# Cross-attention and mixture-of-experts layer: the head rebuilt, with query weights first, keys by contraction tile and value products turned round

## What was changed

The inputs are packed: tokens, identity and gate weights come in one transfer, then the query weights in two, then keys' weights and context together in one transfer per contraction tile of 128. All three key tiles are now split products, in the order contraction tile by contraction tile; q stays native. The Newton steps go to VectorE, in three batches (q; key tile 0; key tiles 1 and 2). The copy of the transposed tokens goes from VectorE to ScalarE. GpSimd writes its constants before the layer-norm power, not after. The first 12 attention steps run key tile by key tile over four head groups, the rest head group by head group. The value product has the probabilities stationary (128x100) and 17 value columns moving, and accumulates with tokens on the partitions: the copy and the transpose of each group are gone.

```diff
-            for k in range(KT):
-                sp.dma_start(c_t[:, k, :], ctx_t[:, k, :]).then_inc(c_in[k], 16)
-                sp.dma_start(w_k[:, k, :], w_kqv[0][:, k, :]).then_inc(wk_in[k], 16)
-                if k == 0:
-                    sp.dma_start(x_in_sb[:, :], x).then_inc(x_in, 16)
-                    sp.dma_start(id32[:, :], eye).then_inc(eye_in, 16)
...
+            sp.dma_start(head_sb[:, :], head).then_inc(head_in, 16)
+            for i in range(2):
+                ks = slice(i * KT // 2, (i + 1) * KT // 2)
+                sp.dma_start(w_q[:, ks, :], w_qv[0][:, ks, :]).then_inc(wq_in[i], 16)
             for k in range(KT):
+                sp.dma_start(ck[:, k, :], ck_in[:, k, :]).then_inc(ck_landed[k], 16)
...
-            layer_scale(rstd_xb, var_x, rstd_x)
             nc.gpsimd.memset(q_blk[:, :, :], 0.0).then_inc(consts, 1)
...
+            layer_scale(rstd_xb, var_x, rstd_x)
             layer_scale(rstd_hb, var_h, rstd_h)
...
+            def newton_steps(b):
...
+                nc.vector.tensor_tensor(nt[0][:, items, :], v, y, ALU.mult).then_inc(newton, 1)
+                dve.wait_ge(newton, done + 1)
+                nc.vector.scalar_tensor_tensor(nt[1][:, items, :], nt[0][:, items, :], -0.5, y, ALU.mult, ALU.mult).then_inc(newton, 1)
+                dve.wait_ge(newton, done + 2)
+                nc.vector.scalar_tensor_tensor(nt[2][:, items, :], nt[1][:, items, :], 1.5, y, ALU.add, ALU.mult).then_inc(newton, 1)
...
+            def project_k(k, t):
+                p = ITEMS.index(("k", t))
+                keys = slice(D + MT[t][0], D + MT[t][0] + MT[t][1])
+                pe.wait_ge(ck_lo_made, k + 1)
+                for n, (a, b) in enumerate(CASES):
+                    last = nc.tensor.matmul(projected(p), ck_parts[a][:, k, keys], ck_parts[b][:, k, 0:D],
+                                            start=(k == 0 and n == 0), stop=(k == KT - 1 and n == 2))
...
                 for i in range(GH):
-                    col = (g * GH + i) * HV
-                    last = nc.tensor.matmul(acc_bank[i * QUAD:(i + 1) * QUAD, (g + 1) % AB, 0:N], v_ext[0:rows, t, col:col + QUAD],
-                                            probs[s % PR][0:rows, i * N:(i + 1) * N], start=(t == 0), stop=(t == MTS - 1))
+                    col, at = (g * GH + i) * HV, ((g - first) * GH + i) * HV
+                    last = nc.tensor.matmul(o_sums(b)[:, at:at + HV], probs[s % PR][0:rows, i * N:(i + 1) * N],
+                                            v_ext[0:rows, t, col:col + HV], start=((g, t, i) == (first, 0, 0)),
+                                            stop=(t == MTS - 1), skip_group_check=True)
...
-            def turn(g):
...
-            keep_warm(7)
-
-            project_k(0, range(2))
+            keep_warm(16)
             pe.wait_ge(xn_made, 1)
...
-            project_k(0, range(2, KT))
             project_q()
-            project_k(2)
-            project_k(3)
+            for k in range(KT):
+                for t in range(MTS):
+                    project_k(k, t)
             pe.wait_ge(id16_made, 1)
             stack_transposes(0)
             project_v(0)
+            project_v(1)
             stack_transposes(1)
-            project_v(1, range(KT - 1))
+            project_v(2, range(KT // 2))
             pe.wait_ge(consts, CONSTS_V)
             scores(0)
             scores(1)
...
+            pe.wait_ge(o_normed, 2)
             keep_warm(8)
```

More of the change, by code:

```diff
@@ L20, with xattn_moe_program @@
 TOP_K = 6
+CONTEXT = 361
 GUESS_SCALE = -0.5 * math.log(2.0) / 2 ** 23
 GUESS_BIAS = 0.5 * math.log(2.0) * (127 - 0.043)
[L27 to L38, removed]
+def xattn_moe_program(nc, head, ck_in, w_qv, w_moe, out):
+    N, D = out.shape
+    _, KT, CW = ck_in.shape
+    M = CONTEXT
+    E = (head.shape[1] - D - P) // KT
     UNITS = w_moe.shape[0]
@@ L49, in xattn_moe_program @@
     GH = 4
-    QUAD = 32
     HG = H // GH
-    STEP = [(g, t) for t in range(2) for g in range(2)] + [(2, 0), (2, 1)] + [(g, 2) for g in range(3)]
-    STEP += [(g, t) for g in range(3, HG) for t in range(MTS)]
+    STEP = [(g, t) for t in range(MTS) for g in range(4)]
+    STEP += [(g, t) for g in range(4, HG) for t in range(MTS)]
     STEPS = len(STEP)
@@ L66, in xattn_moe_program @@
     RAW, RAW_LATER = 7, 2
+    RAW_CK, RAW_Q, RAW_V = 3, 5, 6
     RAW_ALL = RAW + RAW_LATER
     FIRST_LATER = 10
-    SLOT_ORDER = [2, 3, 0, 1, 4, 5]
+    SLOT_ORDER = [3, 4, 5, 0, 1, 2]
     SLOTS = len(SLOT_ORDER)
-    SLOT_K, SLOT_V = 0, 1
+    SLOT_Q, SLOTS_PROJ = 3, (4, 5)
     HI_ON_DVE = (0, 1, 2)
-    assert D == KT * P == CHUNK and MTS == 3 and UNITS * CHUNK == 3 * E * FE and FT == KT and GH * QUAD == P and HV <= QUAD
+    assert D == KT * P == CHUNK and MTS == 3 and UNITS * CHUNK == 3 * E * FE and FT == KT and 4 * GH * HV <= CHUNK
     order = []
@@ L108, in xattn_moe_program @@
         carrier = sb("carrier", [1, 1])
-        raw = [sb(f"raw{i}", [P, KT, CHUNK]) for i in range(RAW)]
-        parts = [[sb(f"w_hi{i}", [P, KT, CHUNK], F32R), sb(f"w_lo{i}", [P, KT, CHUNK], F32R)] for i in range(3)]
+        raw = [sb(f"raw{i}", [P, KT, CHUNK]) for i in range(RAW_CK)]
         staging = ExitStack()
         sb, _ = tensors(staging)
-        w_k, w_q, w_v = [sb(f"w_{n}", [P, KT, D]) for n in "kqv"]
+        ck = sb("ck", [P, KT, CW])
+        sb("ck_left", [P, 2 * KT * CHUNK - KT * CW])
+        w_q, w_v = sb("w_q", [P, KT, D]), sb("w_v", [P, KT, D])
         staging.close()
         sb, _ = tensors(ctx)
-        parts.append([sb("w_hi3", [P, KT, CHUNK], F32R), sb("w_lo3", [P, KT, CHUNK], F32R)])
+        raw += [sb(f"raw{i}", [P, KT, CHUNK]) for i in range(RAW_CK, RAW)]
+        split = ExitStack()
+        sb, _ = tensors(split)
+        wv_parts = [sb("wv_hi", [P, KT, D], F32R), sb("wv_lo", [P, KT, D], F32R)]
+        ck_parts = [sb("ck_hi", [P, KT, CW], F32R), sb("ck_lo", [P, KT, CW], F32R)]
+        split.close()
+        sb, _ = tensors(ctx)
+        parts = [[sb(f"w_hi{i}", [P, KT, CHUNK], F32R), sb(f"w_lo{i}", [P, KT, CHUNK], F32R)] for i in range(4)]
         probs = [sb(f"probs{i}", [P, GH * N]) for i in range(PR)]
@@ L133, in xattn_moe_program @@
         ms, guess, rinv = [sb(name, [P, len(ITEMS), H]) for name in ("ms", "guess", "rinv")]
-        nt = [sb(f"nt{i}", [P, H]) for i in range(3)]
+        nt = [sb(f"nt{i}", [P, len(ITEMS), H]) for i in range(3)]
         proj_bytes = nc.sbuf_base - proj_base
@@ L259, in v_product, with stack, out_group, o_sums @@
         def v_product(t):
-            bank = v_bank[:, t, :] if t < 2 else kq_bank[:, len(ITEMS) - 1, :]
+            bank = v_bank[:, t, :] if t < 2 else kq_bank[:, KQ_BANK[0], :]
             return bank[0:MT[t][1], :]
+        def stack(p):
+            return q_stack if ITEMS[p][0] == "q" else k_stack[ITEMS[p][1] % 2]
+        def out_group(g):
+            return [g in groups for groups in OUT_GROUPS].index(True)
+        def o_sums(b):
+            return (o_bank[0:N, 1, :], o_bank[0:N, 2, :], o_bank[0:N, 0, :], o_last[0:N, :])[b]
+        def projected(p):
+            return kq_bank[0:ROWS[p], KQ_BANK[p], :]
         def hi_count(u):
@@ L299, in _ @@
                     sp.wait_ge(scores_done, STEPS)
+                elif i == RAW_V:
+                    sp.wait_ge(wv_lo_made, 2)
+                elif i == RAW_Q:
+                    sp.wait_ge(kq_done, 1)
+                elif i >= RAW_CK:
+                    sp.wait_ge(ck_lo_made, KT)
                 sp.dma_start(raw[i][:, :, :], w_moe[3 * j + which]).then_inc(raw_in[i], 16)
@@ L331, in _ @@
             nc.gpsimd.memset(top_s[:, TOP_K + 1:8], -2.0).then_inc(consts, 1)
[L333 to L351, removed]
+            layer_scale(rstd_xb, var_x, rstd_x)
             layer_scale(rstd_hb, var_h, rstd_h)
-        CONSTS_SQ, CONSTS_Q, CONSTS_V, CONSTS_TOP = 5, 6, 8, 12
+        CONSTS_SQ, CONSTS_Q, CONSTS_V, CONSTS_TOP = 5, 6, 7, 11
         @block.scalar
@@ L375, in squares, with rsqrt_guess @@
                     sc.wait_ge(consts, CONSTS_SQ)
-                nc.scalar.activation(sq[p % 2][0:rows, :, 0:HD], kq_bank[0:rows, p, :].rearrange("p (h d) -> p h d", d=HD),
+                nc.scalar.activation(sq[p % 2][0:rows, :, 0:HD], projected(p).rearrange("p (h d) -> p h d", d=HD),
                                      ACT.Square, scale=float(HD) ** -0.5).then_inc(sq_made, 1)
-            def rsqrt_guess(p):
-                sc.wait_ge(sums_made, p + 1)
-                nc.scalar.activation(guess[:, p, :], ms[:, p, :].bitcast(I32), ACT.Exp, scale=GUESS_SCALE,
+            def rsqrt_guess(b):
+                items = slice(BATCHES[b].start, BATCHES[b].stop)
+                sc.wait_ge(sums_made, items.stop)
+                nc.scalar.activation(guess[:, items, :], ms[:, items, :].bitcast(I32), ACT.Exp, scale=GUESS_SCALE,
                                      bias=guess_bias[:, :]).then_inc(guess_made, 1)
             def part_hi(p):
-                rows, q = ROWS[p], ITEMS[p][0] == "q"
```

(196 more changed lines are left out.)

121 lines of the change are left out of this document (48 added, 73 removed).

## What the kernel has to compute

```python
x = x + xattn(layernorm(x), ctx)          # x (8, 100, 512), ctx (8, 361, 512)
x = x + ffn(layernorm(x))

def xattn(x, ctx):                        # 32 heads of 16
    q = rmsnorm(heads(x @ Wq.T))
    k, v = split(heads(ctx @ [Wk; Wv].T)) # k and v interleaved in the last axis
    k = rmsnorm(k)
    return softmax(q @ k.T / 4) @ v

def ffn(h):                               # 16 experts of 352, top 6, all computed
    scores = softmax(h @ gate_w.T); cw = top_k(scores, 6)
    return sum_e cw[:, e] * ((silu(h @ Wg[e].T) * (h @ Wu[e].T)) @ Wd[e].T)
```

## Baseline

| what | us |
|---|---|
| median of 3 executions (lowest to highest) | 159.01 (157.91 to 159.89) |
| span of the profiled core (all cores) | 157.7 (153.9 to 157.7) |
| TensorE / VectorE / ScalarE / GpSimd busy | 146.3 / 124.9 / 100.9 / 17.3 |
| first expert product starts, last one ends | 58.77, 154.86 |
| GpSimd memset of q_blk (L324) | 2.8 |
| Newton on GpSimd, first piece of the chain to the norm it releases (L340 to L550) | 23.68 to 33.12 |
| six split matmuls of 512 columns in the head (L779) | 1.43 |
| ScalarE copy of one group's sums out of PSUM (L427) | 0.255 |
| mean granted clock of TensorE, profiled core | 1.000 |

### Profiler output for the unedited kernel

One profiled execution on the slowest core, in us unless ns is written; L12 is line 12 of the kernel. 1 busy time (PEld: TensorE's weight loads), 2 busy tenths in 40 slices (PEclk: granted clock), 3 DMA queues, 4 the chain that ended last, 5 costly groups with the idle time before them and its releaser, 6 DMA issues.

```text
span 157.7 us, 2325 instructions; the slowest of 8 cores (153.9 to 157.7 us)
## 1 busy us (share of the span) xinstructions
PE 146.3 (93%) x871; PEld 98.3 (62%) x871; DVE 124.9 (79%) x148; ACT 100.9 (64%) x119; POOL 17.3 (11%) x50
## 2 busy tenths in 40 slices
PE   6377999978999989999999999999999999999992
PEld 2113357756755537777777777777777777777782
DVE  0079627869999378999998989989898989899331
ACT  3054246859578868999494949587795949490210
POOL 1062048871000010000000000000000000000000
PEclk9999999999999999999999999999999999999999
DMA  5799999998149999778999999999999992000001
GB/s 101 165 343 298 280 337 326 345 351 316 69 127 337 297 268 328 254 254 295 285 310 314 322 351 337 345 351 341 337 349 335 339 360 108 0 0 4 0 0 52
DMA packets 7396, 39.14 MB, mean 248 GB/s; under 512 B 942, under 2 KB 1782, under 8 KB 3162
## 3 DMA queue, kind: packets, MB, share of 16 engines
q1 hardware_dynamic: 7386, 39.00, 75.8%
HBM read 38.79 MB, written 0.20 MB: 247 GB/s over the span
## 4 chain that ended last, share of the span: by engine, by line
PE 80%; POOL 6%; DMA 4%; DVE 3%; ACT 3%; issue 2%; SPq 1%; POOLq 0%; ACTq 0%
PE g_bank L934 19%; PE u_bank L934 19%; PE y_bank L955 18%; PE acc_bank L832 4%; DMA x_in_sb<-in_x 4%; PE s_bank L815 4%; PE kq_bank L749 3%; PE at_bank L945 2%; POOL nt L340 2%; PE kq_bank L760 2%; DVE xhat L623 2%; PE kq_bank L779 2%; POOL nt L342 2%; PE at_bank L849 1%; PE tr_bank L798 1%
## 5 line engine op out<-in xcount | busy, mean ns | idle before, releaser
L534 DVE TENSOR_TENSOR w_lo<-raw,w_hi 128x2048 fp32r<-128x2048 f32 x33 | 74.5, 2283 | 0.1
L367 ACT ACTIVATE w_hi<-raw 128x2048 fp32r<-128x2048 f32 x30 | 55.4, 1915 | 0.0
L504 ACT ACTIVATE a_hi<-at_bank 128x400 fp32r<-128x400 f32 x11 | 5.5, 505 | 24.7 <-PE at_bank L945 24.7
L955 PE MATMUL y_bank<-w_hi,a_hi 128*100 128x512 f32 x40 | 15.8, 395 | 0.0
L955 PE MATMUL y_bank<-w_hi,a_lo 128*100 128x512 f32 x40 | 15.7, 394 | 0.0
L955 PE MATMUL y_bank<-w_lo,a_hi 128*100 128x512 f32 x40 | 15.7, 393 | 0.0
L934 PE MATMUL u_bank<-w_hi,h_hi 128*100 128x512 f32 x44 | 14.3, 406 | 0.0
L934 PE MATMUL g_bank<-w_hi,h_hi 128*100 128x512 f32 x44 | 13.8, 394 | 0.3 <-ACT h_hi L487 0.3
L420 ACT ACTIVATE probs<-s_bank 128x400 f32<-128x400 f32 (+1 forms) x24 | 11.7, 504 | 3.3 <-PE s_bank L815 1.5
L934 PE MATMUL u_bank<-w_lo,h_hi 128*100 128x512 f32 x44 | 13.7, 393 | 0.0
L934 PE MATMUL g_bank<-w_hi,h_lo 128*100 128x512 f32 x44 | 13.7, 392 | 0.0
(11 more groups left out here) (142 smaller groups left out, 218.3 us busy)
## 6 DMA issues: line engine op xcount, KB each, us to landing
raw<-in_w_moe SPq DMA_DIRECT2D x33, 1024.0 KB, 10.8
w_k<-in_w_kqv SPq DMA_DIRECT2D x4, 256.0 KB, 6.9
w_q<-in_w_kqv SPq DMA_DIRECT2D x4, 256.0 KB, 6.9
w_v<-in_w_kqv SPq DMA_DIRECT2D x2, 512.0 KB, 9.4
c_t<-in_ctx_t SPq DMA_DIRECT2D x4, 180.5 KB, 6.7
x_in_sb<-in_x SPq DMA_DIRECT2D x1, 200.0 KB
out<-x SPq DMA_DIRECT2D x2, 100.0 KB
id<-in_eye SPq DMA_DIRECT2D x1, 64.0 KB, 6.3
```

Of the source, the lines that this page charges most:

```text
L367: nc.scalar.activation(part(u, 0)[:, :, :], raw[raw_index(u)][:, :, :], ACT.Copy).then_inc(hi_made, 1)
L504: nc.scalar.activation(a_parts[j % 2][0][:, :, :].rearrange("p k t -> p (k t)"), at_bank[:, j % 2, 0:FT * N], ACT.Copy).then_inc(a_hi_made, 1)
L534: nc.vector.tensor_tensor(part(u, 1)[:, :, :], raw[raw_index(u)][:, :, :], part(u, 0)[:, :, :].bitcast(F32), ALU.subtract).then_inc(lo_mad ...
L955: last = nc.tensor.matmul(y_bank[0:N, :], a_parts[j % 2][a][:, f, :], part(u, b)[:, f, :], start=(j == 0 and f == 0 and n == 0), stop=(j = ...
```

## Expected

TensorE was taken as the bound, its gapless expert stream moving with the head's end: first scores 5.5 us earlier, some 3 given back in attention, about 2.6 net, 159.0 to 156.4 us; 8 in 10 between 153.5 and 159.5.

## Measured

The kernel now needs 11.5% more time.

The changed kernel takes 177.37 us (median; 177.31 to 177.40 in the executions compared) against 159.45 us before (157.91 to 159.89 in those compared): a ratio of 1.115 between the executions compared, with a 95% interval of 1.105 to 1.124. The forecast was 156.4 us. The changed kernel itself wasn't timed on the chips of the experiments.

A forecast was written before the change was run, and what follows sets the result against it.

The forecast's parts named there:

- a step of attention at about 0.82 us: Attention: TensorE sets the pace at about 0.82 us a step, against 0.63 before; 24 steps are 19.7 us.
- the head start: Head, up to the first scores: they come at about 30.7 us in place of 36.19, 5.5 us earlier.
- The forecast's own terms: End of attention: first scores at 30.7, 19.7 us of steps, 1.4 for values, 1.5 for key transposes; about 53.5 against 55.8.
- the 0.63 us of the gate logits: Attention's value products: stationary 128x100 fp32 operands with few moving columns cost 0.63 us for four, as in the gate logits.
- The strongest way to be slower: Attention: value products also hold up scores, 1.05 us a step, 162 us; slower by over 2% had chance 0.11.
- The parts at the beginning: Start of the head: tokens land at 5 to 6 us, normalization takes about 0.7, q products start near 9.5.
- the key products: Head: thirty-six split key matmuls at 0.24 us end near 22 us, against about 27.5.
- the step that let the latency of the Newton steps hide behind the first two value tiles: Head, before the first scores: Newton's latency is covered by the first two value tiles, 5.7 us.

## Review

### Why the prediction was wrong

**The main cause.** The changed kernel is slower because of the turned value product, and most of its price is that TensorE's granted clock falls to half (1.2 of 2.4 GHz) from 45 to 75 us. Spans of single cores show it, taken where the clock in the expert stream was full or nearly so. The old kernel has 156.0 us and the changed one 175.0. The turned product put into the old kernel alone gave 175.65; taken out of the changed kernel, with the old step order, it gave 156.2. With one useless 512-column matmul added to 21 of the 24 steps, the clock held in 19 of 24 spans, and these fell to 165.0 us.

**The step that failed.** The prediction priced a step of attention at about 0.82 us, from TensorE rows taken at full clock, and let that price stand for all 24 steps. The price was right at that clock: the trace shows 0.81 to 0.82 us a step at about 40 us. What failed is the silent term, the clock under those steps. From 45 us a step took 1.55 us on average. Of the 19.0 us between the spans of 175.0 and 156.0, some 4.6 are the dearer step at full clock: 24 times 0.82 less 0.63. The run with one added matmul agrees: 165.0, less 21 times 0.22 for the added ones, is 160.4, or 4.1 above the old kernel on the same chip. The other 14.4 us are the clock. The chain of the changed kernel gives as much: 15 steps at 1.55 in place of 0.82 are 11.0 us, the last three value products 1.9 (3.86 for three times 0.64), and the warming matmuls 1.5 (3.24 for 1.73).

**The second step that failed** is the head start: first scores 5.5 us earlier were forecast, and on the slowest cores 0.3 us was found. By an estimate from the spans above, without the fall of the clock the kernel would still have been some 4 to 5 us slower, and not 2.6 us faster. On the median of the eight cores the first scores even came later, at 35.7 us for 33.9. (The forecast's own terms put the end of attention at 53.3 us, where it wrote 53.5; that changes nothing here.)

**What the profile could have said.** The old step sent 400 score columns and, four heads at once, 100 value columns per pass through the array; the new one sends the same scores and 17 columns behind every 128x100 load. Weight loads were busy for 2.75 of 5 us before, and for 4.96 of 5 after the fall; TensorE was counted busy in both. The forecast took the 0.63 us of the gate logits, four products of nearly this form (16 columns for 17), as the price; but those stood alone between wide expert products and said nothing of thirty microseconds of them in a row. The Trainium skill, in "TensorE: Matmul & The Clock Gate", section "What's actually happening", says that the gated clock is the default and that activity releases it; the trace agrees in that the clock came back from 0.50 to 1.00 at about 75.7 us, during the eight 512-column matmuls. Its section "Why this matters for your kernels" warns of idle gaps between bursts. Here no gap over 0.5 us stood in the 6 us ahead of the fall, and in the old head with the turned product TensorE was busy for 5.00 of 5 us; the measurement decides: these products, without gaps, didn't hold the clock.

**The strongest way to be slower** was named as value products that hold up the scores, 1.05 us a step and 162 us. It had the right stage, but another mechanism, and 3 us where 18 came.

**Where the head start went.** The parts at the beginning were right: tokens landed at 4.4 us (5 to 6 forecast), the normalization took 0.55 us for 3.30, the query products started at 8.0 us. The Trainium skill, in "GPSIMD Engine Reference", section "Key points", says that GpSimd shares its SBUF interfaces with VectorE; 3.30 to 0.55 us, once the 2.8 us memset no longer ran beside it, agrees. Then it was lost. The first keys were split and ready only at 13.66 us, so TensorE idled 2 us and ran most of the next products at half clock until about 17.6; the key products ended at 23.8, not 22. And the step that let the latency of the Newton steps hide behind the first two value tiles was wrong: with them on its list VectorE had no idle time over 0.4 us from 21.3 to 36.7 us, and TensorE stood for 2.8 us at 30 us, waiting for VectorE to copy the turned queries out of PSUM. The timeline of the changed kernel:

```profile
6.20 0.55 DVE L612 TENSOR_SCALAR xhat<-head_sb,mv_x,rstd_xb 100x512 f32<-100x512 f32 x1 [0.67 <-POOL rstd_xb L345]
13.66 0.50 PE L742 MATMUL kq_bank<-ck_hi 128*128 128x512 f32 x1 [1.96 <-DVE ck_lo L592]
32.85 1.05 PE L770 MATMUL tr_bank<-id,k_stack 128*128 128x128 f16 x16 [2.81 <-DVE q_blk L571]
```

In the kernel with the old value product and the new head, those copies moved ahead brought the first scores at 31.3 to 31.9 us for 34.8 to 36.0. This shows that the order of the engines' work in the head decided it, mainly VectorE's; ScalarE's order was changed in the same run. It didn't shorten the kernel (core spans 157.95 for 156.25 us), since the next key tile came late in turn.

**What stays open.** On one of two chips some cores of the kernel with the old value product and the new head were granted 0.82 of the clock on average in each of six executions, and so in seven of eight with the copies moved ahead, and none of the old kernel's in seven; the runs don't explain it. Nor do they tell what about the turned products lets the clock go, the 17 columns or the loads, or what must stand among them to keep it.

### What to carry to other kernels

A TensorE price read at full clock holds only while the clock does: when a change narrows the moving operand for tens of microseconds, price the whole stretch at half clock as a rival (here 1.55 us a step for 0.82), and say where wide matmuls are left in it. Turning a product round to save a copy and a transpose can cost more than both, if it trades four packed 100-column products for four full loads with 17 columns each: 0.64 us for 0.24, even at full clock. And an engine that takes over another's latency-bound work can become the next wait; look at what stands behind it in its queue.

### What the runs showed of the hardware

- The clock fell to 0.50 while TensorE was busy for every microsecond, on all eight cores of the profiled execution of the changed kernel and on four of four cores looked at of the old kernel with the turned product; the mean clocks of the changed kernel's other executions fit (0.90 to 0.91 on the undisturbed cores, for 0.98 to 1.00 before). It came back at about 75.7 us, behind the last thin product at 72.7 and most of eight 512-column fp16 matmuls, which took 3.24 us for 1.73.
- One 512-column fp16 matmul in a step of 1.03 us: on the four cores compared 19 of 24 spans kept the clock and 5 lost it, and those were 17.5 us longer. Two in a step of 1.25 us: 16 of 16 kept it.
- Four fp32 products of 128x100 stationary and 17 moving columns took 0.64 us at full clock and 1.19 us at half; four heads packed in 32-column quarters, 100 columns moving, took 0.24 us at full clock.
- A VectorE tensor_scalar of 100x512 fp32 took 3.30 us beside a GpSimd memset and 0.55 us without. The memset ran from 9.85 to 12.62 us, the other from 9.94 to 13.23: it ended 0.61 us behind the memset, about what it takes alone.
